# MLP products in column halves, the mean taken off their results, LayerNorm offsets on GpSimd, and a new order

### What is the reference?

```python
def _smooth_quant_linear(x, w):
    s = sqrt(amax_x / amax_w)                       # per feature, maxima over rows
    xs, ws = x / s, w * s
    x_q, w_q = round(xs / x_scale), round(ws / w_scale)   # scales: row maximum / 127
    return x_q @ w_q.T * x_scale * w_scale.T

x = x + tanh(g_xattn) * experts(layernorm(x), fside, ctx)     # 512 -> 512 (gate, up 256) -> 512
y = layernorm(x)
thought = layer_norm(y)[:, -1, :] @ agg_w + agg_b             # one row of each batch
for _ in range(4):
    t = gelu(layer_norm(thought) @ d1_w + d1_b)               # 512 -> 2048
    thought = thought + (t @ d2_w + d2_b)                     # 2048 -> 512
broadcast = (thought @ bc_w + bc_b)[:, None, :]
out = y + sigmoid(y @ gate_w + gate_b) * broadcast
x = x + tanh(g_ffn) * layer_norm(out)
```

### What was edited?

The MLP's products (`wide`, `deep`) are computed in two halves of 256 columns, each into a bank of its own. ScalarE copies each half out (`rows`, `rows_h`), and the transposes and folds after it take the halves separately. From the second MLP step on, `LHS` is the thought times gamma without the mean subtracted; a new column of `LHS` holds gamma itself, so that the product gives its column sums `CS` once, and `shift` works out `W1 - CS * mean * rstd`, which `t1` adds. The factor of the LayerNorms' offset comes off VectorE (`nb`, `nb1` are gone): VectorE writes the negated mean, and GpSimd multiplies it right behind its power. GpSimd's row scalings and the addition of beta are cut into pieces of 512 columns. The loads of `X` of batch 0 are issued on two queues. In the last LayerNorm the statistics of tiles 0, 1 and of tiles 2, 3 are made ready separately. Batch 2 now has its last token's LayerNorm as a group of its own, as batch 3 had. All five order lists are new, of which the diff shows parts.

```diff
@@ -36,91 +36,96 @@
 
 
 PE_ORDER = steps_of("""
...
-    gate.2.0.3.0 turn_y.3.3 gate.2.0.0.1 gate.2.0.1.1 gate.2.0.2.1 gate.2.0.3.1 sum.1 gate.2.1.0.0 gate.2.1.1.0
-    gate.2.1.2.0 gate.2.1.3.0 deep.0 sumsq.1 turn_y.3.2 turn_y.3.0 gate.2.1.0.1 gate.2.1.1.1 gate.2.1.2.1 gate.2.1.3.1
-    fold.0 gate.2.2.0.0 gate.2.2.1.0 sum.2 gate.2.2.2.0 gate.2.2.3.0 gate.2.2.0.1 gate.2.2.1.1 gate.2.2.2.1 sumsq.2
-    wide0.0 wide1.0 turn_y.3.1 gate.2.2.3.1 turn_h.0 gate.2.3.0.0 gate.2.3.1.0 gate.2.3.2.0 deep.1 gate.2.3.3.0 fold.1
...
+    gate.2.0.3.0 gate.2.0.0.1 gate.2.0.1.1 turn_y.3.3 gate.2.0.2.1 gate.2.0.3.1 gate.2.1.0.0 gate.2.1.1.0 sum.1
+    gate.2.1.2.0 gate.2.1.3.0 gate.2.1.0.1 deep.0.0 deep.0.1 sumsq.1 fold.0.0 fold.0.1 turn_y.3.2 gate.2.1.1.1
+    gate.2.1.2.1 gate.2.1.3.1 turn_y.3.0 sum.2 gate.2.2.0.0 gate.2.2.1.0 gate.2.2.2.0 sumsq.2 gate.2.2.3.0
+    gate.2.2.0.1 gate.2.2.1.1 gate.2.2.2.1 gate.2.2.3.1 gate.2.3.0.0 gate.2.3.1.0 wide.0.0 wide.0.1 turn_y.3.1
+    turn_h.0.0 turn_h.0.1 gate.2.3.2.0 gate.2.3.3.0 gate.2.3.0.1 deep.1.0 deep.1.1 fold.1.0 fold.1.1 gate.2.3.1.1
...
+    rows.4.1 rows.5.0 rows.5.1 diag.0 tanh.3.3 osum.0 osum.1 rescale.0.0 rescale.0.2 rescale.0.1 osum.2 rescale.1.1
+    rescale.1.0 rescale.1.2 osum.3 rescale.2.2 rescale.2.0 rescale.2.1 rescale.3.1 rescale.3.2""")
...
+    var.5 thb.3 shift.3 t1.3 th.4 bt diag.2 diag.3 sigmoid.3 diag.1 osums.0 centre_o.0.0 ostats.0 centre_o.0.1
+    centre_o.0.2 centre_o.0.3 out.0.3 osums.1 ostats.1 centre_o.1.0 centre_o.1.1 centre_o.1.2 centre_o.1.3 osums.2
+    centre_o.2.0 ostats.2 out.1.3 centre_o.2.1 centre_o.2.2 osums.3 centre_o.2.3 ostats.3 centre_o.3.0 centre_o.3.1
+    centre_o.3.2 centre_o.3.3 out.2.3 out.3.0 out.3.3""")
 
...
+    add_x.3.1 rstd1.3.1 rsb.1 rsb.2 add_beta.2.0 add_beta.2.1 rsb.3 add_beta.3.3 rsb.4 add_beta.3.2 rsb.5 rstdo.0.0
+    add_beta.3.0 add_beta.3.1 rstdo.0.1 rstdo.1.0 out.0.2 out.0.0 rstdo.1.1 out.0.1 out.1.1 rstdo.2.0 rstdo.2.1
+    out.1.0 out.1.2 out.2.2 out.2.1 out.2.0 rstdo.3.0 rstdo.3.1 out.3.1 out.3.2""")
...
-    store.1.1 store.0.0 store.0.3 store.1.0 store.1.2 store.1.3 store.2.3 store.0.2 store.0.1 store.2.2 store.2.1
-    store.3.0 store.3.3 store.2.0 store.3.1 store.3.2""")
+    store.1.1 store.0.1 store.0.2 store.1.3 store.2.2 store.0.3 store.0.0 store.1.2 store.2.1 store.2.0 store.1.0
...
+        half_bank = [ps[1], ps[3]]
...
-            for j in range(J):
+            for j in (0, 2):
                 sp.dma_start(X[:, 0, j], x_d[0, :, j]).then_inc(x0_in[j], 16)
...
             def rstd(b):
                 pool.wait_ge(var_ready, b + 1)
-                power(RSTD[:].rearrange("p (a b) -> p a b", b=2), pairs(VE[:], 0, 2),
-                      NHALF[:].rearrange("p (a b) -> p a b", b=2), rstd_ready)
+                link(pool.tensor_tensor(two(RSTD[:]), pairs(VE[:], 0, 2), two(NHALF[:]), ALU.pow))
+                pool.tensor_tensor(two(NB[:]), pairs(NM[:], 0, 2), two(RSTD[:]), ALU.mult).then_inc(nb_ready, 1)
...
             def scale(t, row_t, tiles, done):
-                pool.tensor_tensor(t, t, row_t.unsqueeze(1).to_broadcast([P, tiles, row_t.shape[-1]]),
-                                   ALU.mult).then_inc(done, 1)
+                per = D // row_t.shape[-1]
+                for n in range(0, tiles, per):
+                    ins = pool.tensor_tensor(t[:, n:n + per], t[:, n:n + per],
+                                             row_t.unsqueeze(1).to_broadcast([P, per, row_t.shape[-1]]), ALU.mult)
+                ins.then_inc(done, 1)
...
-            def add_beta(b):
+                    link(pool.tensor_tensor(two(RSTD1[:, g]), pairs(VE1[:], 0, 2), two(NHALF[:]), ALU.pow))
+                    ins = pool.tensor_tensor(two(NB1[:, g]), pairs(NM1[:], 0, 2), two(RSTD1[:, g]), ALU.mult)
+                ins.then_inc(nb1_ready, 1)
...
+            def add_beta(b, j):
                 pool.wait_ge(rows_scaled, 3)
-                pool.wait_ge(y_ready, J * (b + 1))
-                pool.tensor_tensor(X[:, b], X[:, b], BET_ROW[:].unsqueeze(1).to_broadcast([P, J, D]),
-                                   ALU.add).then_inc(x1b_ready, 1)
...
-            def rstdo(b):
-                pool.wait_ge(varo_ready, b + 1)
-                power(RSTDO[:, b].rearrange("p (a b) -> p a b", b=2), pairs(VEO[:, b], 0, 2),
-                      NHALF[:].rearrange("p (a b) -> p a b", b=2), rstdo_ready)
+            def rstdo(b, h):
+                pool.wait_ge(varo_ready[h], b + 1)
+                power(RSTDO[:, b, 2 * h:2 * h + 2], VEO[:, b, spot(2 * h):spot(2 * h) + 2], NHALF[:, 0:2], rstdo_ready[h])
...
+            for j in (1, 3):
+                act.dma_start(X[:, 0, j], x_d[0, :, j]).then_inc(x0_in[j], 16)
...
-            def rows(n):
-                act.wait_ge(ready["deep"], n + 1)
-                act.activation(ROWS[:], ps[1][:, :], ACT.Copy).then_inc(rows_ready, 1)
-
-            def rows_h(s):
-                act.wait_ge(ready["wide1"], s + 1)
-                act.activation(ROWS[:], ps[1][:, :], ACT.Copy).then_inc(rows_h_ready, 1)
+            def rows(n, h):
+                act.wait_ge(ready["deep"], 2 * n + h + 1)
+                act.activation(ROWS[:, halves[h]], half_bank[h][:, 0:D // 2], ACT.Copy).then_inc(rows_ready, 1)
+
+            def rows_h(s, h):
+                act.wait_ge(ready["wide"], 2 * s + h + 1)
+                act.activation(ROWS[:, halves[h]], half_bank[h][:, 0:D // 2], ACT.Copy).then_inc(rows_h_ready, 1)
 
...
+                if nm is not None:
+                    dve.tensor_scalar(pairs(nm[:], first, 3), six(mv[:, :, 0], first), -1.0, None, ALU.mult)
                 dve.tensor_scalar(pairs(ve, first, 3), six(mv[:, :, 1], first), eps, None, ALU.add).then_inc(done, 1)
-
-            def minus_mean(tiles, mv, rs, nb_, done):
-                lo, hi = min(tiles), max(tiles) + 1
-                dve.scalar_tensor_tensor(out=nb_[:, lo:hi], in0=mv[:, lo:hi, 0], scalar=-1.0, in1=rs[:, lo:hi],
-                                         op0=ALU.mult, op1=ALU.mult).then_inc(done, 1)
 
...
             def lhs(n):
-                dve.wait_ge(centre_done, n)
+                if n <= 2:
+                    dve.wait_ge(centre_done, n)
+                else:
+                    dve.wait_ge(th_ready, n)
                 dve.wait_ge(beta_done, 1)
                 if n == 2:
                     dve.tensor_copy(LHS[:, :, B], COLS[:, 16:20])
+                    dve.tensor_copy(LHS[:, :, B + 1], COLS[:, 12:16])
 
                 gamma = COLS[:, 0:4] if n == 1 else COLS[:, 12:16]
-                dve.tensor_tensor(LHS[:, :, 0:B], CEN[:], cb(gamma), ALU.mult).then_inc(lhs_ready, 1)
+                dve.tensor_tensor(LHS[:, :, 0:B], CEN[:] if n <= 2 else TH[:], cb(gamma), ALU.mult).then_inc(lhs_ready, 1)
 
...
+                if s == 0:
+                    add = W1[:].rearrange("p g c -> p (g c)").unsqueeze(2).to_broadcast([P, 4 * C, B])
+                else:
+                    dve.wait_ge(shift_done, s)
+                    add = SHIFT[:]
+                dve.tensor_tensor(flat, flat, add, ALU.add).then_inc(t1_ready, 1)
+
+            def shift(s):
+
+                dve.wait_ge(rsb_ready, s + 2)
+                link(dve.tensor_tensor(MRS[:], MU[:], RSB[:], ALU.mult))
+                link(dve.tensor_tensor(SHIFT[:], CS[:].rearrange("p g c -> p (g c)").unsqueeze(2).to_broadcast([P, 4 * C, B]),
+                                       MRS[:].unsqueeze(1).to_broadcast([P, 4 * C, B]), ALU.mult))
+                dve.tensor_tensor(SHIFT[:], W1[:].rearrange("p g c -> p (g c)").unsqueeze(2).to_broadcast([P, 4 * C, B]),
+                                  SHIFT[:], ALU.subtract).then_inc(shift_done, 1)
 
             def th(n):
...
             def ostats(b):
                 moments(range(2, J), lambda j: ps[fin.bank["fin_y", b, j]][:, :], STO[:, b], MVO[:, b], VEO[:, b], FFN_EPS,
-                        varo_ready, lambda j: (ready["fin_g"], J * b + j + 1), (SSUMO[:, b], ("osum", b)))
+                        varo_ready[1], lambda j: (ready["fin_g"], J * b + j + 1))
+
+            def osums(b):
+                dve.wait_ge(sums, sums_after["osum", b])
+                dve.tensor_scalar(pairs(VEO[:, b], 0, 3, 4 * J), six(SSUMO[:, b], 0), 1.0 / D, FFN_EPS, ALU.mult,
+                                  ALU.add).then_inc(varo_ready[0], 1)
...
-            def wide(chunks):
-
-                for c in chunks:
+            def wide(s, h):
+                pe.wait_ge(lhs_ready, s + 2)
+                if s == 0:
+                    pe.wait_ge(d1_in, 16)
+                for c in range(C):
                     for g in range(4):
-                        ins = pe.matmul(ps[1][Q * g:Q * g + Q, :], LHS[:, c], D1[:, c, g * D:(g + 1) * D],
+                        ins = pe.matmul(half_bank[h][Q * g:Q * g + Q, 0:D // 2], LHS[:, c],
+                                        D1[:, c, g * D + h * D // 2:g * D + (h + 1) * D // 2],
```

(109 more changed lines are left out.)

157 lines of the change are left out of this document (67 added, 90 removed).

### Where does the old version spend its time?

The page is one execution under the profiler, slowest core; times in us unless marked ns, Lnnn a source line. Parts: engine busy times, 40 slices in busy tenths (PEclk is TensorE's granted clock), DMA queues, the critical chain, the costliest instruction groups (busy, mean ns, idle before and its releaser), DMA issues.

```text
span 275.2 us, 4113 instructions
## 1 busy us (share of the span) xinstructions
PE 214.1 (78%) x1421; PEld 157.1 (57%) x1429; DVE 175.4 (64%) x398; ACT 140.7 (51%) x255; POOL 131.6 (48%) x91
## 2 busy tenths in 40 slices
...
GB/s 141 401 369 422 418 161 152 1 0 130 24 77 2 0 76 2 0 0 4 219 383 10 2 152 85 70 0 0 4 0 2 0 2 0 0 2 0 146 249 218
DMA packets 12452, 27.03 MB, mean 98 GB/s; under 512 B 992, under 2 KB 3088, under 8 KB 11536
## 3 DMA queue, kind: packets, MB, share of 16 engines
...
q10 hardware_dynamic: 288, 0.00, 0.1%
...
## 4 chain that ended last, share of the span: by engine, by line
PE 57%; DVE 15%; ACT 9%; issue 7%; POOL 7%; DMA 2%; POOLq 1%; SPq 1%; DVEq 0%; ACTq 0%
PE bank L1174 17%; PE bank L1070 9%; PE bank L1231 6%; PE bank L1196 5%; PE bank L1262 4%; DVE TOP L827 4%; PE bank L1147 4%; PE bank L1098 3%; DVE MX L771 3%; PE bank L1125 3%; DMA W<-in_fside_BxS2xS_dram 2%; DVE ST L734 2%; PE bank L1254 2%; POOL X L521 2%; PE bank L1240 2%
## 5 line engine op out<-in xcount | busy, mean ns | idle before, releaser
L1174 PE MATMUL bank<-YT,GATE 128*128 128x256 f32 x256 | 66.3, 394 | 0.3 <-issue 0.3
L1174 PEld LDWEIGHTS bank<-YT,GATE 128*128 128x128 f32 x256 | 46.1, 194 | 12.8 <-issue 7.9
L771 DVE TENSOR_REDUCE MX<-bank 128x4 f32<-128x512 f32 x48 | 31.9, 683 | 8.1 <-PE bank L1070 7.9
L446 POOL TENSOR_TENSOR RSB<-VAR,NHALF 128x4 f32<-128x4 f32 x5 | 5.0, 1010 | 46.4 <-DVE VAR L970 46.4
L484 POOL TENSOR_TENSOR X<-X,Z 128x512 f32<-128x512 f32 x16 | 20.1, 1272 | 0.6 <-DVE Z L918 0.5
L498 POOL TENSOR_TENSOR X<-X,BET_ROW 128x2048 f32<-128x2048 f32 x4 | 18.2, 4551 | 4.2 <-ACT YTMP L656 4.2
L446 POOL TENSOR_TENSOR S<-RT,HALF 128x4 f32<-128x4 f32 (+1 forms) x8 | 6.8, 856 | 27.4 <-DVE RT L798 27.2
L734 DVE BATCH_NORM_STATS2 ST<-X 128x6 f32<-128x512 f32 x26 | 16.6, 681 | 4.8 <-DMA X<-in_x_dram 3.9
L675 ACT ACTIVATE GT<-bank,GBH 128x512 f32<-128x512 f32 x16 | 10.8, 683 | 16.0 <-PE bank L1174 15.9
L1070 PE MATMUL bank<-IDENT,XN 128*128 128x128 f32 x64 | 14.2, 376 | 6.1 <-DVE MX L771 4.4
L1147 PE MATMUL bank<-WQT,XQT 128*128 128x512 bf16 x60 | 15.9, 401 | 3.6 <-issue 3.5
...
## 6 DMA issues: line engine op xcount, KB each, us to landing
...
```

The lines of the kernel that those rows point to most:

```text
L446: pool.tensor_tensor(dst, src, exponent, ALU.pow).then_inc(done, 1)
L771: dve.tensor_reduce(dst, ps[acc.bank[(kind,) + at_]][:, :].rearrange("p (c q) -> p c q", q=P), AX.X, ALU.max, apply_absolute_value=True).t ...
L1174: ins = pe.matmul(ps[acc.bank["gate", b, m]][:, half], GATE[:, c, m * P:(m + 1) * P], YT[b][:, c, half], start=(c == 0), stop=(c == C - 1) ...
```

### What were the times without the change?

| what | value |
|---|---|
| median of 3 runs (lowest, highest) | 275.92 us (272.3, 277.04) |
| the profiled execution's own time | 277.04 us |
| its span in the trace | 275.2 us |
| TensorE matmul busy | 214.1 us (78%) |
| VectorE busy | 175.4 us (64%) |
| ScalarE busy | 140.7 us (51%) |
| GpSimd busy | 131.6 us (48%) |
| chain that ended last, by engine | PE 57%, DVE 15%, ACT 9%, issue 7%, POOL 7%, DMA 2% |

### What was expected?

The prediction took TensorE's throughput as the bound where the MLP runs. Its terms, for MLP, first queue, waits and output statistics, summed as 275.9 - 1.0 - 0.8 - 1.5 - 1.0 = 271.6 us, range 264.5 to 278 us.

### Did it help?

The kernel now needs 4.2% less time.

The changed kernel takes 264.65 us, the median of 12 runs (261.38 to 265.81). The kernel before, run beside it, takes 276.54 us, also 12 runs (272.3 to 278.63). The ratio is 0.9575, with a 95% interval of 0.9495 to 0.9654. The changed kernel spreads by 4.4 us from run to run, the kernel before by 6.3 us. Those means are 263.36 us for the changed kernel and 275.06 us for the kernel before, 11.7 us apart.

The account below looks back on a forecast made before the run.

Parts of the forecast that it names:

- its most uncertain term: The reordered steps ahead of the MLP, said to be what the range of 264.5 to 278 us mostly stands for.
- The MLP can only give back TensorE's idle time, about 1 us: Over the whole MLP, gate products already fill the waits, so a shorter step returns only TensorE's idle time, about 1 us.
- The halves keep up at 56 ns an instruction: In the MLP's large products, 64 instructions go at 56 ns each, like the 16-bit transposes, within 0.2 us a step.
- The rival: In the MLP, float32 halves at 80 ns cost 12 us more, about 284 us; slower by over 2% had chance 0.15.
- Two issues of 0.42 us off the first queue, 0.8 us: At the start, two issues of 0.42 us leave the queue in front of the first weights, worth about 0.8 us.
- 1.5 us back from the waits between 140 and 160 us: Ahead of the MLP, TensorE idles 3.05 us; shorter GpSimd pieces, batch 2's early group and fewer VectorE round trips return 1.5 us.
- 1 us from the statistics by pairs: Behind the last matmul, making the output statistics ready by pairs of tiles recovers about 1 us.

### Why the prediction missed the size

**The cause.** The operations and the orders bring the gain together. With the new orders and the old operations the kernel took a mean of 276.95 us, about 3 us more than the kernel before (ratio 1.0108). With the new operations and the old orders it took 271.12 us, 0.8 to 2.7 us less than the kernel before. With both it takes 263.36 us against 275.06 us, 11.7 us less. So most of the gain comes only when both are there. By place, most of it lies in the expert part, ahead of the MLP. With that part alone changed, the kernel took 269.20 us against 273.67 us; with the MLP and the end alone changed, 272.21 us. In the traces of these two kernels the MLP's first mean comes 6.5 us earlier with the new expert part; between the traces of the kernel before and the changed one, it comes 10.2 us earlier, of 13.9 us in all.

**How they need each other.** The new order makes batch 0's smoothing factors first. In the kernel before, that order alone brought the ratio they start from 3.8 us forward, yet the scale behind it only 1.2 us, and the time nothing clear of its noise (275.11 us, ratio 1.0041). VectorE ran into GpSimd: two two-input operations took 1.10 and 3.38 us, where 0.15 and 1.22 us are usual. With short GpSimd pieces and the offsets off VectorE, both scalings take 1.2 us there and GpSimd does the waiting: its own small product lasts 0.62 us instead of 0.20 us, and its four pieces 5.92 us. From the ratio to the scale it is then 10.0 us instead of 13.2 us. In the changed kernel's trace the scale comes 5.4 us earlier than before (27.55 against 32.94 us), in two other traces with the same start 4.0 and 4.4 us earlier. Putting the offsets back on VectorE in the changed kernel cost 2.3 us between ratio and scale and 3.5 us at the end (266.86 us).

The Trainium skill has the mechanism, in "SBUF — State Buffer", section "Who interferes with whom": a VectorE instruction with two SBUF inputs contends with a GpSimd instruction that reads SBUF, and whichever comes first has the port for its whole length. The traces agree. The clearest pair stands in the changed kernel's MLP, where a product of 128x4, 0.16 us when alone, starts just behind a GpSimd piece and ends with it:

```profile
187.26 1.27 POOL L524 TENSOR_TENSOR X<-X,BET_ROW 128x512 f32<-128x512 f32 x1
```

```profile
187.32 1.23 DVE L1025 TENSOR_TENSOR MRS<-MU,RSB 128x4 f32<-128x4 f32 x1 [1.13 <-POOL RSB L467]
```

**Step by step.** The prediction had the direction right and the size wrong: it gave 4.3 us (275.9 to 271.6 us), and 11.7 us were measured. That 264.65 us still lies in its range, 0.15 us from the lower end, is luck as much as foresight, though it did name the reordered expert part as its most uncertain term.

- *The MLP can only give back TensorE's idle time, about 1 us.* About right for the size of the stretch: by the trace it gave 2.4 us (about 0.9 us of it two gate products that moved ahead), and with the MLP and the end changed alone the kernel gained 1.5 us. It missed what the halves make possible. In the new orders, undoing them and the mean took the kernel to 270.63 us, 7.3 us more, with 4.6 us of idle time on TensorE instead of 0.1 us, since the new lists keep fewer gate products between its dependent steps.
- *The halves keep up at 56 ns an instruction.* Right: `wide` took 3.59 us for 64 instructions, 56 ns each, against 3.57 us for 32. The rival, that slower halves would bring the time to 284 us, fell with it. The lines of the chain in the changed kernel follow; behind the last matmul the chain before had 2.34 us of issue and a last addition of 1.22 us.

```profile
171.38 3.59 PE bank L1235 x64
...
177.29 3.59 PE bank L1262 x64
...
252.93 1.54 POOL RSTDO L467 x2
254.47 0.07 issue
254.54 1.26 POOL X L545
```

- *Two issues of 0.42 us off the first queue, 0.8 us.* The right mechanism, the size too small. Back on one queue the first statistics started 1.3 us later and the kernel took 266.02 us, 2.7 us more, of which the noise leaves the size open.
- *1.5 us back from the waits between 140 and 160 us.* This is the step that failed. It priced the expert part from TensorE's idle time near its end. The expert part gave 6.5 us between the traces of the two kernels with only one part changed, and 10.2 us between the traces before and after, where this term and the queue's together had 2.3 us. The gain starts in the first 28 us, on VectorE: 4.0 to 5.4 us at batch 0's scale. The prediction read no row of VectorE's early chain, where the 3.37 us of the one blocked scaling stood.
- *1 us from the statistics by pairs.* About right: the stretch behind the last matmul went from 13.7 to 12.4 us. No run undid this alone.

**What stays open.** The clock is not the main part. The kernels with only the expert part and with only the MLP and the end changed differ by 6.5 us at the MLP's start, with the same TensorE busy time ahead of it (120.38 and 120.32 us) at a mean granted clock of 0.91 and 0.90. The kernel before took 271.8 to 275.3 us at 0.919, and the changed kernel 264.6 to 265.8 us at 0.925 and 0.926. But in the traces before and after, TensorE was busy ahead of the MLP for 124.51 and 116.62 us at 0.85 and 0.92, and how much of the 3.7 us beyond 6.5 us is that clock, or is what fuller engines make of it, no run separates. What adds to the 4.0 to 5.4 us of batch 0's scale on the way to the MLP was not followed to single operations. The changed kernel was not run again beside the experiments, and the kernel before had a mean of 275.06 us beside it but 273.7 and 273.8 us beside the experiments, so a difference of an experiment to the changed kernel is uncertain by about 1.3 us on top of its spread.
